# Scores of batch 0 from doubled projections in place of stacked tiles, in a Flamingo layer on eight cores

## The chip, the cores and the metric

The program runs on all 8 cores of one Trainium2 chip. Each core takes 2 of the 16 batches and every weight; no data passes between cores. The metric is the device time of the slowest core in microseconds. Times inside the profile count from the first instruction of the core that was profiled, the slowest of the eight.

## The reference, cut to what matters

```python
def attn(q, c, wq, wk, wv, wo):              # 16 heads of 16 channels, 256 tokens, 256 channels
    scores = einsum('bhqd,bhkd->bhqk', heads(q @ wq.T), heads(c @ wk.T)) / sqrt(16)
    a = softmax(where(causal, scores, -inf))
    return merge(einsum('bhqk,bhkd->bhqd', a, heads(c @ wv.T))) @ wo.T
x = x + tanh(g_xattn) * attn(layernorm(x), ctx, ...)
h = layernorm(x)                             # then a top-2 gate over 8 experts with softmax scores
for e in range(8):                           # the experts share wi and wo and differ by a rank-16 term
    out += gate[e] * (relu(h @ wi.T + bi + (h @ A[e].T) @ B[e].T) @ wo.T + bo)
x = x + tanh(g_ffn) * out
```

## The kernel before, in words

All is float32. A product is made of rounded parts: each operand is split into a high part (ScalarE copies and rounds) and a low part (VectorE or GpSimd subtracts), and TensorE adds high x high, high x low and low x high in one PSUM bank. A projection of one batch is thus 12 matmuls of 128x256 (`products`, L425).

Each engine walks one list written by hand, `STEPS`, in order; semaphores tie the engines together by the PSUM banks. `("k", 0)` is the key projection of batch 0, `xT` transposes the normalised x, `q` and `v` are the other projections, `S` the scores with queries on the partitions (only for the row maxima), `mT` the transpose of the maxima, `ST` the scores with keys on the partitions minus the maxima, followed by ScalarE's exp and GpSimd's causal mask, `AV` attention times values, `raw`, `oT` and `nT` evacuation, normalisation and transposes, `wo` the output projection, `ln2` the second layernorm (a chain of small VectorE operations), `x2T` its transpose, `lg` the gate's logits, `a`, `m1`, `m2`, `base`, `up1`, `up2` and `down` the expert layer.

For the scores all parts of a head lie stacked on the partitions: 16 rows of high, 16 of high or low, 16 of low part (`SROWS` = 48), so that one matmul gives the whole split product, and one row more of ones against the negative maxima. Two heads, at rows 0 and 64, are worked side by side. The stacks `q_stack` and `k_stack` are written by DMAs (`stack`, L348, 12 for each batch; `stack_max`, L368, for the maxima), issued by SP's queue and, for half of batch 0, by POOL's. Every `S` step ends with two causal matmuls (L528). One `S` or `ST` step serves two quads of heads; six steps of each make a batch.

```python
            for kind, part in (("k", 0), ("k", 1), ("q", 0), ("q", 1)):
                stack(sp, stacked[0], kind, 0, 0, part)
            load_weight(WI_0)
            load_weight(WI)
...
            load_weight(WB)
            stack_max(0, 0)
```

## Time and profile before

| what | us |
|---|---|
| median of 2 runs | 129.97 (129.37 to 130.57) |
| the profiled execution | 130.4 |
| its span on the slowest core | 128.7 (the eight cores: 123.3 to 128.7) |
| busy: TensorE, VectorE, ScalarE, GpSimd | 103.5, 71.7, 46.9, 44.4 |

The execution's time is 1.7 us longer than its span; what is worked out from rows of the trace is a span.

### The profile page before, as it was taken

To read this page: it belongs to the slowest core of one execution; us is meant where nothing else is said; L and a number is where in the kernel's file an instruction comes from. 1 tells how busy PE (TensorE), PEld (TensorE's weight loads), DVE (VectorE), ACT (ScalarE), POOL (GpSimd) and SP (SyncE) were. 2 spreads that over 40 slices of the span, in tenths; PEclk is the share of its full clock that TensorE was granted. 3 is DMA by queue.
4 is the path that set the end of the run, shared out by engine and by line. 5 is a ranking of instruction groups with operands and counts; after the bars stand their busy time and mean duration, and the time that the engine had idled before them with its cause. 6 is when DMAs were issued, how large, how long until landed. Compare 5 with 4: busy or idle time off the path is not lost.

```text
span 128.7 us, 2091 instructions; the slowest of 8 cores (123.3 to 128.7 us)
## 1 busy us (share of the span) xinstructions
PE 103.5 (80%) x765; PEld 81.9 (64%) x767; DVE 71.7 (56%) x193; ACT 46.9 (36%) x93; POOL 44.4 (35%) x57
## 2 busy tenths in 40 slices
PE   6909773809771699986789769999999999999991
PEld 2208772605340465554557436998999999999981
DVE  1727998206664165261152812486689899964362
ACT  3113751304100084357846433011457220256500
POOL 7214496006700025925432289000006612005500
PEclk9995999997555555599955865579999999999999
DMA  3686699999999200750000000000000000002002
GB/s 84 173 241 205 107 135 140 167 281 137 123 137 162 93 0 4 213 147 17 4 0 8 0 0 0 0 5 0 0 0 0 5 0 0 3 5 82 0 0 82
DMA packets 8298, 8.87 MB, mean 69 GB/s; under 512 B 1344, under 2 KB 7712, under 8 KB 8288
## 3 DMA queue, kind: packets, MB, share of 16 engines
q1 hardware_dynamic: 8000, 7.95, 31.1%
q0 software_dynamic: 288, 0.79, 3.8%
q8 instruction: 6, 0.10, 0.4%
q14 instruction: 4, 0.03, 0.1%
HBM read 5.00 MB, written 0.52 MB: 43 GB/s over the span
## 4 chain that ended last, share of the span: by engine, by line
PE 59%; DMA 21%; DVE 7%; ACT 5%; SPq 3%; issue 2%; POOL 1%
PE bank L425 30%; DMA q_stack<-a_lo 12%; PE bank L445 9%; DMA cin<-in_ctxT 5%; PE bank L568 5%; PE bank L550 4%; DMA q_stack<-max_row 4%; PE bank L528 2%; PE bank L524 2%; SPq L348 2%; PE bank L499 2%; ACT early L693 2%; DVE xn L779 2%; PE bank L579 2%; PE bank L585 1%
## 5 line engine op out<-in xcount | busy, mean ns | idle before, releaser
L889 DVE TENSOR_REDUCE neg_max<-bank 128x2 f32<-128x512 f32 (+1 forms) x24 | 15.3, 686 | 18.1 <-PE bank L528 18.1
L982 POOL TENSOR_SCALAR_AFFINE_SELECT early<-early 128x256 f32<-128x256 f32 (+1 forms) x24 | 11.4, 485 | 27.2 <-ACT early L693 26.7
L987 POOL TENSOR_TENSOR h_lo<-late,h_hi 128x512 fp32r<-128x512 f32 x7 | 9.5, 1357 | 32.6 <-DVE h_hi L934 32.6
L717 ACT ACTIVATE late<-bank,bi_sb 128x256 f32<-128x256 f32 x32 | 12.9, 474 | 17.3 <-PE bank L425 16.5
L693 ACT ACTIVATE early<-bank 128x512 f32<-128x512 f32 x24 | 13.0, 593 | 14.9 <-PE bank L550 14.9
L524 PE MATMUL bank<-k_stack,q_stack 48*128 48x128 f32 (+1 forms) x64 | 9.3, 402 | 9.5 <-DMA q_stack<-a_lo 3.8
L524 PEld LDWEIGHTS bank<-k_stack,q_stack 48*128 48x128 f32 x64 | 7.0, 275 | 13.2 <-issue 12.0
L550 PE MATMUL bank<-q_stack,k_stack 49*128 49x256 f32 (+1 forms) x64 | 8.3, 365 | 2.3 <-ACT early L693 1.7
L568 PE MATMUL bank<-early,v_ones 128*32 128x128 f32 (+1 forms) x128 | 9.3, 448 | 0.8 <-POOL early L982 0.8
L550 PEld LDWEIGHTS bank<-q_stack,k_stack 49*128 49x128 f32 x64 | 5.8, 233 | 6.4 <-issue 6.4
L425 PE MATMUL bank<-a_hi,wb_hi 128*128 128x256 f32 x32 | 9.2, 286 | 0.3 <-DVE a_lo L924 0.3
L445 PE MATMUL bank<-w_hi,h_hi 128*128 128x256 f32 x32 | 9.2, 289 | 0.1
L425 PE MATMUL bank<-xT_hi,wi_hi 128*128 128x256 f32 x32 | 9.3, 290 | 0.0
L445 PE MATMUL bank<-w_lo,h_hi 128*128 128x256 f32 x32 | 9.0, 282 | 0.0
L445 PE MATMUL bank<-w_hi,h_lo 128*128 128x256 f32 x32 | 9.0, 282 | 0.0
L425 PE MATMUL bank<-a_hi,wb_lo 128*128 128x256 f32 x32 | 9.0, 281 | 0.0
L425 PE MATMUL bank<-xT_hi,wi_lo 128*128 128x256 f32 x32 | 9.0, 281 | 0.0
L425 PE MATMUL bank<-xT_lo,wi_hi 128*128 128x256 f32 x32 | 9.0, 281 | 0.0
L425 PE MATMUL bank<-a_lo,wb_hi 128*128 128x256 f32 x32 | 9.0, 281 | 0.0
L930 DVE TENSOR_TENSOR late<-late 128x512 f32<-128x512 f32 x8 | 6.0, 754 | 5.1 <-ACT late L717 3.9
L528 PE MATMUL bank<-causal,ident_b 128*128 128x256 bf16 (+1 forms) x24 | 8.2, 438 | 0.0
L568 PEld LDWEIGHTS bank<-early,v_ones 128*32 128x32 f32 x128 | 4.7, 147 | 5.1 <-issue 3.1
(150 smaller groups left out, 244.6 us busy)
## 6 DMA issues: line engine op xcount, KB each, us to landing
late<-in_wiT SPq DMA_DIRECT2D x2, 512.0 KB, 11.3
late<-in_w2T SPq DMA_DIRECT2D x1, 1024.0 KB, 7.1
xin<-in_x SPq DMA_DIRECT2D x2, 256.0 KB, 5.6
cin<-in_ctxT SPq DMA_DIRECT2D x2, 256.0 KB, 7.8
k_stack<-a_hi SPq DMA_DIRECT2D x4, 128.0 KB, 12.7
q_stack<-a_hi SPq DMA_DIRECT2D x4, 128.0 KB, 14.3
late<-in_bT SPq DMA_DIRECT2D x1, 512.0 KB, 15.5
out<-late SPq DMA_DIRECT2D x4, 128.0 KB, 1.7
```

The costliest lines, as they stand in the source:

```text
L425: last = mm(dst, lhs[a](i), rhs[b](i), start=first, stop=True, skip_group_check=True)
L445: last = mm(dst, a[:, slot, t * P:(t + 1) * P], w2[w][:, c, :], start=(c == 0 and k == 0 and t < banks), stop=True, skip_group_check=True)
L524: mm(ps_of(both[m])[:, n * width:(n + 1) * width], q_stack[b][rows, 4 * i + j, q0:q0 + P], k_stack[b][rows, 4 * i + j, 0:width], start=(n ...
L528: mm(edge, ident_b[:], causal[:].to_broadcast([P, len(heads), P]), start=False, stop=True, skip_group_check=True).then_inc(full[nth(fill)[ ...
L550: last = mm(ps_of(both[m])[:, n * width:(n + 1) * width], k_stack[b][rows, 4 * i + j, k0:k0 + P], q_stack[b][rows, 4 * i + j, SEQ - width: ...
L568: last = mm(ps[HSLOT * j:HSLOT * (j + 1), c0 + kt * P:c0 + SEQ], v_ones[:, v0:v0 + HSLOT], src, start=(kt == 0), stop=(kt == 1), skip_grou ...
L693: nc.scalar.activation(probs[:, u % PSLOTS, part, :], ps_of(fill)[:], ACT.Exp, scale=SCALE).then_inc(taken[nth(fill)[0]], 1)
L717: last = nc.scalar.activation(dst[:, i, :], ps[:, i * SEQ:(i + 1) * SEQ], ACT.Relu, bias=bi_sb[:, c:c + 1])
L889: v.tensor_reduce(neg_max[:, b, i, m, h0:h0 + n, min(part, 1)], ps_of(fill)[:].rearrange("p (n w) -> p n w", w=width), AX.X, ALU.max, nega ...
L930: v.tensor_tensor(hidden[:, n % HSLOTS], relu1[:, n % 2], relu2[:, n % 2], ALU.add).then_inc(hidden_ready, 1)
L982: p_.affine_select(out=blk, in_=blk, pattern=[[0, n], [1, P]], compare_op=ALU.is_ge, fill=0.0, base=0, channel_multiplier=-1).then_inc(mas ...
L987: p_.tensor_tensor(h_lo[:, slots_of(n), :], hidden[:, n % HSLOTS], h_hi[:, slots_of(n), :], ALU.subtract).then_inc(h_ready, 1)
```

## The change

The projections `q` and `k` of batch 0 use weights in which each head channel stands twice, side by side, so that a head fills 32 rows and four heads a tile; each is two blocks of 12 matmuls (`project_twice`). On their way out of PSUM the keys become high part on even rows and low part on odd ones (`k2_hi_lo`, by a sign per row), the queries `q2` and `q2_lo`. A score is then two matmuls on 32 rows, one with `q2`, one with `q2_lo`. Steps `("sc", 0, n, k)` make the `S` scores of pair n and the `ST` scores of pair k together (a pair is two heads; either may be None), in `score`; the maxima enter the `ST` bank pair by a matmul of the maxima, broadcast, with the identity. The doubled weights are written by two strided copies and two strided subtractions each; batch 1 uses the plain weights, split again (`split_again`, `again_lo`). The batch 0 stacks and their 12 + 4 DMAs (and 2 of ones) go; batch 1 keeps its stacks. On SP's queue all of `wi` and `bT` are now loaded ahead of the stacks, and `w2T` behind them. The two `warm` steps go. The order of the steps is new, and `oT` and `nT` of batch 1 stand behind `("up1", 0, 0)`.

```diff
 STEPS = [
-    ("k", 0), ("xT", 0), ("half", 0, "q"), ("q", 0), ("lo", 0, "q"), ("k", 1), ("half", 0, "v"), ("v", 0),
-    ("half", 1, "v"), ("xT", 1), ("half", 1, "q"), ("q", 1), ("lo", 1, "q"), ("v", 1), ("warm", 0, 2),
-
-    ("S", 0, 0, 0), ("S", 0, 0, 1), ("S", 0, 0, 2), ("S", 0, 1, 0), ("mT", 0, 0), ("S", 0, 1, 1), ("S", 0, 1, 2),
-
-    ("S", 1, 0, 0), ("ST", 0, 0, 0), ("S", 1, 0, 1), ("mT", 0, 1), ("ST", 0, 0, 1), ("S", 1, 0, 2), ("ST", 0, 0, 2),
-    ("S", 1, 1, 0), ("ST", 0, 1, 0), ("mT", 1, 0), ("AV", 0, 0), ("AV", 0, 2), ("raw", 0, 0), ("S", 1, 1, 1),
-    ("ST", 0, 1, 1), ("S", 1, 1, 2), ("ST", 0, 1, 2),
-
-    ("mT", 1, 1), ("ST", 1, 0, 0), ("AV", 0, 1), ("AV", 0, 3), ("raw", 0, 1), ("ST", 1, 0, 1), ("ST", 1, 0, 2),
-    ("oT", 0, 0), ("oT", 0, 1), ("nT", 0), ("ST", 1, 1, 0), ("wo", 0), ("ln2", 0), ("AV", 1, 0), ("AV", 1, 2),
-    ("raw", 1, 0), ("ST", 1, 1, 1), ("ST", 1, 1, 2), ("warm", 1, 2), ("AV", 1, 1), ("x2T", 0), ("AV", 1, 3),
-
-    ("lg", 0), ("first", 0), ("raw", 1, 1), ("a", 0), ("oT", 1, 0), ("oT", 1, 1), ("second", 0), ("base", 0, 0),
-    ("base", 0, 1), ("m1", 0), ("nT", 1), ("m2", 0),
-
-    ("up1", 0, 0), ("wo", 1), ("ln2", 1), ("up1", 0, 1), ("base", 0, 2), ("up2", 0, 0), ("up2", 0, 1),
-    ("up1", 0, 2), ("base", 0, 3), ("x2T", 1), ("up1", 0, 3), ("up2", 0, 2), ("lg", 1), ("first", 1), ("a", 1),
+    ("k", 0, 0), ("k", 0, 1), ("xT", 0), ("q", 0, 0), ("q", 0, 1), ("k", 1),
+
+    ("sc", 0, 0, None), ("v", 0), ("sc", 0, 1, None), ("xT", 1), ("lo", 0, "q"), ("sc", 0, 2, None), ("q", 1),
+    ("sc", 0, 3, 0), ("lo", 1, "q"), ("v", 1), ("sc", 0, 4, 1), ("sc", 0, 5, 2), ("AV", 0, 0), ("sc", 0, 6, 3), ("sc", 0, 7, 4),
+    ("AV", 0, 2), ("raw", 0, 0), ("sc", 0, None, 5), ("S", 1, 0, 0), ("sc", 0, None, 6), ("AV", 0, 1), ("S", 1, 0, 1),
+    ("sc", 0, None, 7), ("S", 1, 0, 2), ("mT", 1, 0), ("S", 1, 1, 0), ("AV", 0, 3), ("raw", 0, 1), ("S", 1, 1, 1),
+    ("oT", 0, 0), ("oT", 0, 1), ("S", 1, 1, 2), ("nT", 0), ("mT", 1, 1), ("ST", 1, 0, 0), ("wo", 0), ("ln2", 0),
+    ("ST", 1, 0, 1), ("ST", 1, 0, 2), ("x2T", 0), ("ST", 1, 1, 0), ("AV", 1, 0), ("lg", 0), ("first", 0), ("AV", 1, 2),
+    ("raw", 1, 0), ("a", 0), ("ST", 1, 1, 1), ("second", 0), ("base", 0, 0), ("ST", 1, 1, 2), ("base", 0, 1), ("m1", 0),
+    ("AV", 1, 1), ("AV", 1, 3), ("raw", 1, 1), ("m2", 0),
+
+    ("up1", 0, 0), ("oT", 1, 0), ("oT", 1, 1), ("up1", 0, 1), ("up2", 0, 0), ("nT", 1), ("base", 0, 2), ("up2", 0, 1), ("wo", 1),
+    ("ln2", 1), ("up1", 0, 2), ("base", 0, 3), ("up1", 0, 3), ("x2T", 1), ("up2", 0, 2), ("lg", 1), ("first", 1), ("a", 1),
     ("down", 0, 0), ("up2", 0, 3), ("down", 0, 1), ("second", 1), ("m1", 1), ("down", 0, 2), ("base", 1, 0),
     ("bias", 0), ("down", 0, 3),
...
+    if kind == "ST" and b == 0:
+        return (4, 5)
+    if kind == "S":
+        return (order_of(fill) % 3,)
+    if kind == "ST":
+        return (4 + order_of(fill) % 2,)
+    if kind in ("k", "q") and b == 0:
...
+
+
+        wv, wo = (pair(n, DK, D) for n in ("wv", "wo"))
+        wq1, wk1 = (pair(n, DK, D) for n in ("wq1", "wk1"))
         ab, wb = pair("ab", DK, NAG), pair("wb", 1, FF)
         wi, w2 = pair("wi", DK, FF), pair("w2", CHUNKS, D)
+
+
+        wq, wk = ([part[:, at:at + 4, :].rearrange("p (n a) c -> p n (a c)", n=DK) for part in w2] for at in (0, 4))
         bi_sb = sb("bi_sb", [P, CHUNKS], F32)
         bo2 = sb("bo2", [P, D], F32)
...
             load_weight(AB)
-            sp.wait_ge(consts, 1)
-            for b in range(NB):
-                for m in range(DK):
-                    row = 64 * m + SROWS
-                    sp.dma_start(k_stack[b][row:row + 1, :, :].bitcast(F32), ones).then_inc(ones_stacked, 16)
-            for kind, part in (("k", 0), ("k", 1), ("q", 0), ("q", 1)):
-                stack(sp, stacked[0], kind, 0, 0, part)
             load_weight(WI_0)
             load_weight(WI)
+            load_weight(WB)
             for part in range(2):
                 for m in range(DK):
-                    stack(sp, stacked[1], "k", 1, m, part)
-            for part in range(2):
-                for m in range(DK):
-                    stack(sp, stacked[1], "q", 1, m, part)
-            load_weight(WB)
-            stack_max(0, 0)
-            stack_max(0, 1)
-            load_weight(W2)
+                    stack(sp, "k", m, part)
+            sp.wait_ge(consts, 1)
+            for m in range(DK):
+                row = 64 * m + SROWS
+                sp.dma_start(k_stack[row:row + 1, :, :].bitcast(F32), ones).then_inc(ones_stacked, 16)
...
-            stack_max(1, 1)
+            for part in range(2):
+                for m in range(DK):
+                    stack(sp, "q", m, part)
+            load_weight(W2)
+            stack_max(0)
+            stack_max(1)
             for n in range(NB * T):
                 sp.wait_ge(out_ready, n + 1)
...
                     return last
+            def twice(part, n, m, i):
+
+                return part[:, n, (GROUPS * m + i) * P:(GROUPS * m + i + 1) * P]
+
+            def project_twice(kind, m):
+
+                ps = ps_of((kind, 0, m))
+                w, src = (wq, (xT_hi, xT_lo)) if kind == "q" else (wk, (c_hi, c_lo))
+                wait_free(pe, (kind, 0, m))
+                pe.wait_ge(w_lo, (WQ if kind == "q" else WK) + 1)
+                pe.wait_ge(xT_hi_ready if kind == "q" else c_hi_ready, 1)
+                for n_parts, parts in enumerate((RIGHT_HI, RIGHT_LO)):
+                    if n_parts == 1:
+                        if kind == "q":
+                            wait_taken(pe, ("xT", 0))
+                        else:
+                            pe.wait_ge(c_lo_ready[0], 1)
+                    for i in range(GROUPS):
+                        for n in range(DK):
+                            for a, b in parts:
+                                last = mm(ps[:, i * SEQ:(i + 1) * SEQ], twice(w[a], n, m, i), src[b][:, n, 0:SEQ],
+                                          start=(i == 0 and n == 0 and (a, b) == (0, 0)), stop=True, skip_group_check=True)
+                return last
...
+            def score(n, k):
+
+                if k is not None:
+                    wait_free(pe, ("ST", 0, k))
+                    wait_taken(pe, ("S", 0, k))
+                    quad, j0 = heads_of(k)
+                    both = pair_of(("ST", 0, k))
+                    for j in range(2):
+                        for t in range(T):
+                            dst = both[:, j, P * t:P * (2 * t + 1)].rearrange("p (a c) -> p a c", c=P)
+                            mm(dst, max0[:, quad, j0 + j, t:t + 1].to_broadcast([P, P]), ident_r[:].unsqueeze(1).to_broadcast([P, t + 1, P]),
+                               start=(t == 0), stop=False, skip_group_check=True)
+                if n is not None:
+                    wait_free(pe, ("S", 0, n))
+                    if n == 0:
+                        wait_taken(pe, ("k", 0, 0))
+                        wait_taken(pe, ("q", 0, 0))
+                    if n == 2:
+                        wait_taken(pe, ("k", 0, 1))
+                        wait_taken(pe, ("q", 0, 1))
+                for stage in range(4):
+                    t, low = divmod(stage, 2)
+                    for j in range(2):
+                        for name, x in (("S", n), ("ST", k)):
+                            if x is None:
+                                continue
+                            quad, j0 = heads_of(x)
+                            row = 32 * (j0 + j)
+                            rows = slice(row, row + 32)
+                            at = slice(P * t, P * (2 * t + 1))
+                            q, kk = q2_lo if low else q2, k2_hi_lo
+                            dst = pair_of((name, 0, x))[:, j, :]
+                            if name == "S":
+                                last = mm(dst[:, at], q[rows, quad, P * t:P * (t + 1)], kk[rows, quad, 0:P * (t + 1)],
+                                          start=(stage == 0), stop=False, skip_group_check=True)
+                            else:
+                                at = slice(0, SEQ) if t == 0 else slice(SEQ, 3 * P)
+                                last = mm(dst[:, at], kk[rows, quad, P * t:P * (t + 1)], q[rows, quad, P * t:SEQ],
+                                          start=False, stop=(stage == 3), skip_group_check=True)
+                                if stage == 3 and j == 1:
+                                    last.then_inc(full[nth(("ST", 0, k))[0]], 1)
+                if n is not None:
+                    for j in range(2):
+                        edges = pair_of(("S", 0, n))[:, j, :].rearrange("p (a c) -> p a c", c=P)[:, ::2, :]
+                        last = mm(edges, ident_b[:], causal[:].to_broadcast([P, 2, P]), start=False, stop=True, skip_group_check=True)
+                    last.then_inc(full[nth(("S", 0, n))[0]], 1)
+
             def step(s):
                 kind, b = s[0], s[1]
...
+                if n in (WK, WQ):
+                    copy(into_half(dst[0], 0), from_stage(stage))
+                    copy(into_half(dst[0], 1), from_stage(stage)).then_inc(w_hi, 1)
+                    return
                 copy(dst[0][:], stage).then_inc(w_hi, 1)
+
+            def split_again(n):
+
+                copy((wq1 if n == WQ else wk1)[0][:], weights[n][2]).then_inc(w1_hi, 1)
...
+                if kind == "sc":
+                    if s[3] is not None:
+                        quad, j0 = heads_of(s[3])
+                        u = turn(0, quad)
+                        if s[3] == 0:
+                            act.wait_ge(w_lo, AB + 1)
+                        wait_full(act, ("ST", 0, s[3]))
+                        dst = probs[:, u, j0 * 3 * P:(j0 + 2) * 3 * P].rearrange("p (j t) -> p j t", j=2)
+                        nc.scalar.activation(dst, pair_of(("ST", 0, s[3])), ACT.Exp, scale=SCALE).then_inc(taken[nth(("ST", 0, s[3]))[0]], 1)
+                    return
+                if kind in ("k", "q") and b == 0:
+                    m = s[2]
+                    wait_full(act, s)
+                    if kind == "k":
+                        if m == 0:
+                            act.wait_ge(signs_known, 1)
+                        nc.scalar.activation(k2_signed[:, GROUPS * m:GROUPS * (m + 1), :], halves(ps_of(s)), ACT.Copy,
+                                             scale=sign[:]).then_inc(k_hi_ready, 1)
+                    else:
+                        copy(q2[:, GROUPS * m:GROUPS * (m + 1), :], halves(ps_of(s))).then_inc(q_hi_ready, 1)
...
-                if s == ("q", 0):
+                if s == ("k", 0, 1):
                     split_context(1)
+                    split_again(WK)
+                if s == ("q", 0, 0):
                     split_weight(WV)
+                    split_again(WQ)
                 if s == ("k", 1):
                     split_weight(WO)
                     split_weight(AB)
-                if s == ("S", 0, 0, 0):
+                if s == ("q", 1):
                     split_weight(WI_0)
-                if s == ("mT", 0, 0):
+                if s == ("sc", 0, 4, 1):
                     split_weight(WI)
-                if s == ("mT", 0, 1):
+                if s == ("sc", 0, 6, 3):
                     split_weight(WB)
                 if s == ("wo", 0):
                     split_weight(W2)
...
+            def again_lo(n):
+                hi, lo = wq1 if n == WQ else wk1
+                dve.wait_ge(w1_hi, 1 if n == WK else 2)
+                v.tensor_tensor(lo[:], weights[n][2], hi[:], ALU.subtract).then_inc(w1_lo, 1)
...
+                if kind == "sc":
+                    if s[2] is not None:
+                        fill = ("S", 0, s[2])
+                        quad, j0 = heads_of(s[2])
+                        wait_full(dve, fill)
+                        for t in range(T):
+                            last = v.tensor_reduce(max0[:, quad, j0:j0 + 2, t], pair_of(fill)[:, :, P * t:P * (2 * t + 1)],
+                                                   AX.X, ALU.max, negate=True)
+                        last.then_inc(taken[nth(fill)[0]], 1)
+                    return
+                if kind in ("k", "q") and b == 0:
+                    m, ps = s[2], ps_of(s)
+                    groups = slice(GROUPS * m, GROUPS * (m + 1))
+                    dve.wait_ge(k_hi_ready if kind == "k" else q_hi_ready, m + 1)
+                    if kind == "k":
+                        ins = v.scalar_tensor_tensor(out=k2_hi_lo[:, groups, :], in0=halves(ps), scalar=odd[:, 1:2],
+                                                     in1=k2_signed[:, groups, :], op0=ALU.mult, op1=ALU.add)
+                    else:
+                        ins = v.tensor_tensor(q2_lo[:, groups, :], halves(ps), q2[:, groups, :], ALU.subtract)
+                    ins.then_inc(taken[nth(s)[0]], 1)
+                    return
+                if kind in ("half", "q", "v", "mT", "ST", "AV", "raw", "up1", "base", "down"):
...
             normalise(xin, TILES[0], xn_ready)
+            context_lo(0)
+            dve.wait_ge(consts, 1)
+            link(v.tensor_reduce(odd[:], ident[:].rearrange("p (r c) -> p c r", c=2), AX.X, ALU.add))
+            v.tensor_tensor(sign[:], odd[:, 0:1], odd[:, 1:2], ALU.subtract).then_inc(signs_known, 1)
             dve.wait_ge(x_loaded[1], 16)
             statistics(xin, TILES[1])
             for s in STEPS:
-                if s == ("q", 0):
+                if s == ("q", 0, 0):
+                    again_lo(WK)
                     context_lo(1)
                     first_guess(TILES[1])
                     cubic(TILES[1])
-                if s == ("k", 1):
                     newton(TILES[1])
                     normalise(xin, TILES[1], xn_ready)
...
+                if kind == "sc":
+                    if s[3] is not None:
+                        quad, j0 = heads_of(s[3])
+                        wait_taken(pool, ("ST", 0, s[3]))
+                        heads = probs[:, turn(0, quad), j0 * 3 * P:(j0 + 2) * 3 * P].rearrange("p (j t) -> p j t", j=2)
+                        for at in (0, SEQ):
+                            blk = heads[:, :, at:at + P]
+                            p_.affine_select(out=blk, in_=blk, pattern=[[0, 2], [1, P]], compare_op=ALU.is_ge, fill=0.0,
+                                             base=0, channel_multiplier=-1).then_inc(masked, 1)
+                    return
...
+            p_.tensor_copy(ident_r[:], ident[:])
             p_.tensor_copy(ident_b[:], ident[:]).then_inc(consts, 1)
             p_.memset(v_ones[:], 1.0).then_inc(consts, 1)
             split_weight(WK)
             split_weight(WQ)
             split_weight(WV)
-            for part in range(2):
-                stack(pool, [None, others_stacked], "k", 0, 1, part)
-            for part in range(2):
-                stack(pool, [None, others_stacked], "q", 0, 1, part)
             split_weight(WO)
             split_weight(AB)
             split_weight(WI_0)
-            split_weight(WI)
             for s in STEPS:
-                if s == ("ST", 0, 1, 0):
+                if s == ("sc", 0, 5, 2):
+                    split_weight(WI)
+                if s == ("sc", 0, None, 6):
                     split_weight(WB)
                 if s == ("x2T", 0):
                     split_weight(W2)
```

## Rows read from the trace of the kernel before

**Rows 1.** One line of the page: TensorE's granted clock in 40 slices, in tenths.
```profile
PEclk9995999997555555599955865579999999999999
```
**Rows 2.** The chain that ended last, in order of time: start us, us, what.
```profile
9.56 2.52 PE bank L425 x12
...
27.62 15.03 DMA q_stack<-a_lo
...
42.79 1.12 PE bank L524 x8
43.91 0.97 PE bank L528 x2
...
66.80 2.90 PE bank L425 x12
...
76.84 1.05 PE bank L499 x4
...
79.32 4.14 PE bank L425 x18
...
89.22 8.30 PE bank L425 x66
...
106.66 1.42 PE bank L425 x12
```
**Rows 3.** PE in order of time: S and causal, then S, causal, ST, AV, oT; last AV at half clock.
```profile
28.90 0.66 PE L524 MATMUL bank<-k_stack,q_stack 48*128 48x128 f32 x8 [3.74 <-DMA q_stack<-h_lo]
29.50 0.60 PE L528 MATMUL bank<-causal,ident_b 128*128 128x512 bf16 x2
30.03 0.50 PE L524 MATMUL bank<-k_stack,q_stack 48*128 48x256 f32 x4
...
54.84 0.50 PE L524 MATMUL bank<-k_stack,q_stack 48*128 48x256 f32 x4
55.27 0.39 PE L528 MATMUL bank<-causal,ident_b 128*128 128x256 bf16 x2
55.59 0.51 PE L550 MATMUL bank<-q_stack,k_stack 49*128 49x256 f32 x4
...
59.85 1.51 PE L568 MATMUL bank<-early,v_ones 128*32 128x256 f32 x32
...
63.24 1.09 PE L579 MATMUL bank<-ident,cin 128*128 128x128 f32 x8
...
69.63 2.38 PE L568 MATMUL bank<-early,v_ones 128*32 128x256 f32 x32
```
**Rows 4.** POOL in order of time: the low part of the q weights.
```profile
11.17 1.41 POOL L972 TENSOR_TENSOR wq_lo<-early,wq_hi 128x512 fp32r<-128x512 f32 x1 [4.10 <-ACT wq_hi L643]
```
**Rows 5.** DVE in order of time: preparation of batch 1, maxima, then the end of the second layernorm of batch 0.
```profile
14.20 0.68 DVE L790 TENSOR_TENSOR c_lo<-cin,c_hi 128x512 fp32r<-128x512 f32 x1
...
18.27 2.59 DVE L779 TENSOR_SCALAR xn<-xin,moments,norm 128x256 f32<-128x256 f32 x2
...
34.85 1.29 DVE L889 TENSOR_REDUCE neg_max<-bank 128x4 f32<-128x512 f32 x2 [1.25 <-PE bank L528]
...
73.69 0.91 DVE L779 TENSOR_SCALAR xn<-late,moments,norm 128x256 f32<-128x256 f32 x2
```
**Rows 6.** ACT, one pair of exps in order of time.
```profile
45.64 1.09 ACT L693 ACTIVATE early<-bank 128x512 f32<-128x512 f32 x2 [9.88 <-PE bank L550]
```
**Rows 7.** Busy time by stretch: us, PE, PEld, DVE, ACT, POOL (x instructions), PEclk, DMA, GB/s.
```profile
42.80:54.40 11.60, 11.60 (x78) 7.18 (x82) 5.16 (x8) 5.43 (x11) 5.62 (x9) 0.50 0.20 52
54.40:64.60 10.20, 7.44 (x97) 4.81 (x87) 3.21 (x7) 6.74 (x13) 4.58 (x11) 1.00 0.22 64
...
74.90:85.10 10.20, 9.77 (x63) 7.75 (x64) 3.20 (x12) 1.84 (x5) 5.46 (x3) 0.50 0.01 2
```
**Rows 8.** Stack DMAs: queue, count, KB each, median us from issue to landing.
```profile
q_stack<-a_lo SPq DMA_DIRECT2D x2, 128.0 KB, 15.0
...
q_stack<-h_lo POOLq DMA_DIRECT2D x1, 128.0 KB, 9.9
```

227 lines of the change are left out of this document (127 added, 100 removed).

## The prediction, made before the changed kernel ran

> **What bounds the kernel now.** I read the clock line first, then the chain, then the stretches, then TensorE's own order, then the engines that feed it. TensorE is busy for 103.5 of 128.7 us, but from slice 10 to 27 mostly at its lower level [rows 1]. The chain shows why it starts its score work late: the last stack of batch 1 is underway for 15.03 us and lands at 42.66, and only then does TensorE run without a break [rows 2]. Before that its S steps of batch 0, from 28.90 on [rows 3], had to wait for stacks as well. From 89.22, when `up1` of batch 0 starts, nearly every piece of the chain is a matmul, at full clock [rows 2]. So the end is where TensorE reaches 89.22, plus 39.5 us (128.7 - 89.2). I therefore move two things: that moment, and the length of the tail.
>
> **1. Until the first score.** The first k projection waits for the context and starts at 9.56 in both kernels; it took 2.52 us at half clock, and 1.42 at full [rows 2]. Now there are two blocks for k and two for q. One and a half blocks cool, the rest at full clock (full from slice 5 on [rows 1]): k ends near 14.2, the transposes of xT and ScalarE's copy bring 15.5, q ends at 18.5, k of batch 1 at 19.9. The two extra blocks cost 2.8 us of TensorE. The doubled weights' copies and subtractions double the work on ScalarE and GpSimd, but the subtraction for q ends at 12.6 today and is 1.41 long [rows 4]; one more of it and one more copy end near 14.7, ahead of q at 15.5, and those for k lie before the first projection. I cost this at nothing, covered by the k projections; if strided access doubled its price, 17.5, it would cost 2 us. VectorE ends later than TensorE: `newton` and `normalise` of batch 1 now come, with one more weight subtraction, ahead of `q2_lo`. From `c_lo` at 14.20 to the end of xn at 20.86 this chain took 6.7 us, with 0.69 of other work in it and up to 2.6 us of stalls (the two xn operations took 2.59 where two later ones take 0.91) [rows 5]. Started at 16.9 it ends at 20.2 to 22.9, one subtraction more gives 21 to 23.6; I take 22.0 for the first score, against 28.90 [rows 3]. TensorE idles some 2 us there.
>
> **2. The price of a score step.** Rows at full clock: four S matmuls and two causal ones from 54.84 to 55.59, 0.75, of which the causal pair 0.32; eight of 128 columns with their causal pair 1.13 (28.90 to 30.03); four ST 0.45 to 0.5; two AV steps 1.51 [rows 3]. A small score matmul costs 0.075 (128 columns) to 0.107 (256), 0.09 on average. No row shows 32-row matmuls, four groups at once. Bounds: as today's, 16 x 0.09 = 1.45 us for a step with both S and ST, or half of it, 0.72, if twice as many rows run side by side; I take 1.0, between them, since no row favours either end. A maxima matmul has a full 128-row stationary like those of the projections: 0.118 each (1.42 / 12), four are 0.47. Causal 0.32. A double step is 1.8 (bounds 1.5 to 2.3), an S-only one 0.72 + 0.32 = 1.05, an ST-only one 0.72 + 0.47 = 1.2. Eight pairs make 5 x 1.8 + 3 x 1.05 + 3 x 1.2 = 15.8 us, where S and ST of batch 0 took 5.3 + 3.3 at that clock. So the change adds 7 us of TensorE here, and 2.8 above, to be paid from stretches in which it waited for DMAs.
>
> The Trainium skill ("TensorEngine Tiling (Array Packing)", Key Properties) says that a change of tiling mode drains TensorE; every score step goes from 128 rows to 32 and back. In the rows the causal pair between S and ST takes 0.32, where two dense matmuls of 256 columns take 0.24, so two changes cost 0.08 [rows 3]; 22 changes are 0.9 us, half of it in my terms already. The Trainium skill's "TensorE: Matmul & The Clock Gate" (Measured speedup vs the span model) gives 3.07x for four 32-row tiles at once; by that the 16 matmuls, 1.28 us in series at 0.08 each, would take 0.4 us, and the five double steps would be 3 us shorter. No row here shows it.
>
> **3. First score to the end of v of batch 1.** Three S-only steps 3.15, one double 1.8, three projections 4.3, a transpose 0.45, waits for xT and `again_lo` 1.2: 10.9, so 32.9.
>
> **4. To the end of `wo` of batch 0.** Four double steps 7.2, three ST-only 3.6, four AV steps 3.0, S of batch 1 in six steps 2 x 1.13 + 4 x 0.75 = 5.3, oT 1.1 [rows 3], nT 0.5, two mT 0.4, one ST 0.5, `wo` 1.42: 23.0. Waits: twice a double step follows a double step, and the ST bank pair (4 and 5) comes free only after an exp of 768 elements, some 0.8 us by 1.09 for two of 512 [rows 6]; the causal matmuls cover 0.3, so 0.6 each. `mT` of batch 1 stands right behind its last S step, so it waits for 1.29 us of maxima [rows 5]: 1.4 with what is queued behind it, the next S. The second mT and nT wait some 1.8 for VectorE. Sum of waits 4.4. End of `wo`: 32.9 + 27.4 = 60.3, against 69.70 [rows 2]. All this is at full clock, which is the greatest choice I make. For it: from 54.4 to 64.6 the same mixture of S, ST and AV, with TensorE busy 7.4 of 10.2 us, kept the full clock; against it: from 42.8 to 54.4 S, ST and causal matmuls without a gap did not win it back [rows 7]. The changed kernel comes to its scores with projections between them, at full clock, hence the first row is nearer.
>
> **5. To `up1`.** `ln2` follows: from the end of `wo` at 69.70 to xn at 74.60 it took 4.9 us [rows 2, 5]. Before, AV and ST steps lay beside it; now two ST steps do (1.2 us), and TensorE idles. x2T at 65.2. Before, x2T (76.84) to `up1` (89.22) was 12.4 us, to 85.1 at half clock [rows 2, 7]. The new order adds three AV steps (1.2 at half [rows 3], 0.75 and 0.75), three ST (2.1) and takes oT and nT out (2.1): 15.0, so `up1` starts at 80.2.
>
> **6. The tail.** oT and nT of batch 1 now lie in it: 1.1 + 0.5. And between `wo` and x2T of batch 1 only 2.84 us of matmuls are left (`up1`, `base`, `up1`: 24 x 0.118), where there were 5.7, against 4.9 for ln2: 2.0 us of new waiting. 39.5 + 3.6 = 43.1.
>
> **Stacks of batch 1.** Their DMAs are fewer and issued after `wi` and `bT`. The last is issued near 33; with 9.9 to 15.0 us to landing [rows 8] it is there at 43 to 48, and the first S of batch 1 stands near 44: I take no wait, 3.5 us at worst. The maxima's DMAs of batch 1 have over 5 us; the other edits (banks, `max0`, masks of the same size, warm steps gone) end beside other work.
>
> **Sum.** 80.2 + 43.1 = 123.3, against 128.7: 5.4 less, of which 9.0 before `up1` is gained and 3.6 behind it lost. The profiled execution, 130.4, would be 125.0; it lies 0.4 above the median, so 124.6 to 125.0 there. I say 125.0.
>
> **Rivals.** (a) The clock falls in the score work. At half clock S of eight with causal takes 2.1 for 1.13 [rows 2], AV 1.2 for 0.75, `wo` 2.90 for 1.42, and part 4 grows by some 16 us of work less 3 of waits. If half of it is hit, the time is 131.5, if all, 138. It decides from 40% of part 4 on: there the gain of 5.4 is spent. Chance 0.16. (b) The feeding is slower: the strided splits and VectorE's stalls delay the first score to 24, 32-row matmuls cost as much as today's (5 x 0.45) and part of the drain is real. 2 + 2.3 + 1 = 5.3: 130.3, no change. A full drain, taken as the 0.07 us by which the causal pair outlasts the start of what follows it (0.39 busy, 0.32 apart [rows 3]), is 1.5 us for 22 changes. (This is where the Trainium skill's rule on tiling modes, named in part 2, would act.) Chance 0.22. (c) Four groups run side by side (5 x 0.3 less) and the clock comes back earlier around x2T (half of 76.84 to 85.1 saved, 3 us): 120.5. (The Trainium skill's figure for four row tiles, named in part 2, points this way.) Chance 0.14. (d) The DMA wait is not removed but moved: S of batch 1 waits 3.5 us for its stacks, 128. Chance 0.06. The forecast as it stands, 122 to 128: 0.42.
>
> **Numbers.** A measurement tells 2% (127.4 to 132.6 is no change). Faster: most of the forecast, all of (c) and some of (d), 0.56. Slower: most of (a), 0.15. The rest 0.29. The range goes from 119, inside (c), to 133, inside (a).
>
> **What would show it.** First S matmul near 22, `wo` of batch 0 ending near 60, `up1` of batch 0 near 80, the distance from there to the end near 43; full clock until about 62; double score steps of 1.8 us; an idle TensorE of 3 us ahead of x2T of batch 0 and 2 ahead of that of batch 1. Score steps over 3 us at half clock would make it wrong.

## The result, and the profile after

The changed kernel is slower: 141.18 us (median of 11 runs, 140.05 to 141.91) against 130.51 for the kernel before on the same chips (10 runs), a ratio of 1.089 (95% interval 1.084 to 1.094). The forecast was 125.0 with a range of 119 to 133, so the time lies outside it and on the other side. The profiled execution took 140.85 us, its slowest core 139.1. Medians are over all executions; ratios leave out the slow ones, in which one die ran disturbed or which lie over 1.5% above the kernel's fastest, and where none is given below too few others were left, or the kernel computes something else.

The page of the kernel after, engines, slices and chain (the clock line answers to [rows 1]):

```profile
PE 115.2 (83%) x885; PEld 96.3 (69%) x885; DVE 74.8 (54%) x203; ACT 52.0 (37%) x93; POOL 46.1 (33%) x58
...
PEclk9965599955599999955955555699998569999999
...
PE 68%; DVE 15%; ACT 5%; issue 4%; DMA 3%; POOL 3%; SPq 0%
```

No stack DMA is left in the chain, where one of 15.03 us stood in [rows 2]: the change does what it says. The time went elsewhere. I cut the span at the marks that the prediction named. All times are us; the last mark is the end of the span.

| stretch | predicted | after, core 3 | after, core 0 | last repair, core 0 |
|---|---|---|---|---|
| start to first score (part 1) | 22.0 | 26.75 | 25.8 | 21.3 |
| to the end of `wo` of batch 0 (parts 3, 4) | 38.3 | 44.4 | 44.1 | 37.6 |
| to x2T of batch 0 (part 5) | 4.9 | 4.7 | 9.6 | 5.3 |
| to `up1` of batch 0 (part 5) | 15.0 | 17.2 | 16.3 | 11.0 |
| to the end (part 6) | 43.1 | 46.0 | 43.0 | 43.1 |
| span | 123.3 | 139.1 | 138.8 | 118.3 |

Core 3 is the slowest; core 0 is typical of cores 1, 2, 5 and 6 as well. The last column is the best kernel of the experiments, told at their end. The 15.8 us by which core 3 misses the prediction are 4.8 + 6.1 - 0.2 + 2.2 + 2.9.

**The start.** Chain of the kernel after, core 3, in order of time: start us, us, what; `...` marks left-out rows, here and below. It answers to the first rows of [rows 2] and to [rows 4, 5].

```profile
5.57 2.15 ACT w_hi L755 x2
7.79 4.01 POOL w_lo L1152 x2
11.90 5.47 PE psum L542 x24
...
19.50 1.71 DVE wk_lo L936
...
23.40 1.13 DVE norm L915
24.55 0.69 DVE norm L916
25.27 0.74 DVE xn L920 x2
26.01 0.61 DVE q_lo L1008
...
26.75 0.72 PE psum L579 x8
```

An `L` with a number is a line of the changed kernel. Read from top to bottom, TensorE first waits for GpSimd (the k projections start at 11.90, not 9.56), runs both k blocks at half clock (24 matmuls in 5.47), and then, its own work done at 23.42, waits 3.33 us for a VectorE that prepares batch 1 ahead of `q2_lo`.

**The scores.** TensorE of the kernel after, core 3, in order of time: a double step at full clock from the first to the last row, which answers to [rows 3]; then the gap to the next.

```profile
40.62 0.62 PE L556 MATMUL psum<-ident_r,max 128*128 128x128 f32 x4
41.16 0.32 PE L579 MATMUL psum<-k_hi_lo,q 32*128 32x128 f32 x1
41.17 0.38 PE L583 MATMUL psum<-q,k_hi_lo 32*128 32x256 f32 x1
...
41.82 0.39 PE L590 MATMUL psum<-causal,ident_b 128*128 128x256 bf16 x2
43.11 0.73 PE L556 MATMUL psum<-ident_r,max 128*128 128x128 f32 x4 [0.90 <-ACT early L789]
```

The four maxima matmuls take 0.54, the 16 small ones 0.66 (41.16 to 41.82), the causal pair 0.39: 1.59 in all, less than the 1.8 forecast. The row groups do run side by side: the first matmuls of `S` and `ST` start within 0.01 us of each other, and in a step with `ST` alone 8 small matmuls take 0.60 (53.15 to 53.75 on this core), hardly less than 16 in a double step.

**The wait for the second layernorm.** VectorE, then GpSimd, then TensorE of the kernel after, all on core 0, in order of time.

```profile
72.89 0.16 DVE L908 SCALAR_TENSOR_TENSOR norm<-norm 128x2 f32<-128x2 f32 x1
...
74.52 4.43 DVE L916 SCALAR_TENSOR_TENSOR norm<-norm 128x2 f32<-128x2 f32 x1
78.98 0.74 DVE L920 TENSOR_SCALAR xn<-late,moments,norm 128x256 f32<-128x256 f32 x2
```

```profile
74.44 4.50 POOL L1155 TENSOR_TENSOR w_lo<-late,w_hi 128x2048 fp32r<-128x2048 f32 x1
```

```profile
79.54 1.09 PE L615 MATMUL psum<-ident,xn 128*128 128x128 f32 x4 [6.96 <-DVE xn L920]
```

An operation on two numbers per partition takes 0.16 us in one row and 4.43 in another. It ends at 78.95 and GpSimd's subtraction of W2 at 78.94: VectorE stood still for all of it. Nothing in the code makes it wait. TensorE then idled 6.96 us. In the kernel before the same subtraction (4.53 us, from 75.83) started after xn had ended at 74.60 [rows 5]; on core 3 of the kernel after as well (76.26), so its wait there is only 1.61.

**The clock.** Stretches of the kernel after, core 3, with the columns of [rows 7]. A granted clock of 1.00 is TensorE's upper level (2.4 GHz), 0.50 its lower one (1.2 GHz); a mean in between is a mixture in time.

```profile
26.80:46.90 20.10, 18.84 (x173) 15.23 (x174) 8.93 (x17) 7.55 (x10) 7.06 (x8) 0.75 0.70 93
46.90:71.20 24.30, 20.92 (x186) 14.45 (x184) 11.85 (x22) 8.90 (x14) 6.97 (x14) 0.82 0.09 29
69.20:75.90 6.70, 3.87 (x22) 3.19 (x21) 4.15 (x16) 4.62 (x7) 2.53 (x6) 0.50 0.01 2
75.90:93.10 17.20, 17.16 (x131) 13.15 (x131) 5.53 (x20) 5.04 (x11) 7.68 (x8) 0.60 0.01 1
93.10:139.00 45.90, 41.58 (x316) 40.39 (x314) 27.87 (x81) 15.05 (x37) 9.01 (x7) 0.93 0.04 13
```

The granted clock means 0.75 and 0.82 in the first two rows, 0.60 and 0.93 in the last two, where the forecast had 1.00, 1.00, about 0.7 and 1.00. From the first score on it fell four times on this core, and each fall comes after idle time: 3.33 us ahead of the first score, and the waits in brackets here, ahead of the two maxima transposes of batch 1 and of x2T of batch 1.

```profile
58.54 0.27 PE L647 MATMUL psum<-ident,neg_max 128*16 128x128 f32 x1 [1.36 <-DVE neg_max L1064]
...
68.03 0.28 PE L647 MATMUL psum<-ident,neg_max 128*16 128x128 f32 x1 [1.43 <-DVE c_lo L926]
...
105.07 0.67 PE L615 MATMUL psum<-ident,xn 128*128 128x128 f32 x4 [1.48 <-DVE xn L920]
```

The waits of 1.27 and 1.61 us ahead of the last ST step and of x2T of batch 0 lie in the stretch from 69.2 to 75.9, where the clock is down already and stays down; on core 0 it had come back by then and fell again in the wait of 6.96. The waits of 0.90 and 0.59 after the exps brought no fall on this core. From 75.9 to 93.1 TensorE is busy all the time and most of it at half clock, work that [rows 2, 7] held too, in part.

### The profile page after: what moved, and what is told of

The parts are those of the page before. It is cut to its first block, busy times and chain, and to the rows that moved or that the text cites. A ratio compares the mean times of both kernels' runs of the same rounds, so it can differ in the third digit from the quotient of the medians.

```text
span 139.1 us, 2323 instructions; the slowest of 8 cores (135.6 to 139.1 us)
## 1 busy us (share of the span) xinstructions
PE 115.2 (83%) x885; PEld 96.3 (69%) x885; DVE 74.8 (54%) x203; ACT 52.0 (37%) x93; POOL 46.1 (33%) x58
## 4 chain that ended last, share of the span: by engine, by line
PE 68%; DVE 15%; ACT 5%; issue 4%; DMA 3%; POOL 3%; SPq 0%
PE psum L465 26%; PE psum L485 9%; PE psum L680 6%; PE psum L542 4%; PE psum L579 3%; PE psum L556 3%; DMA early<-in_wkT 3%; POOL w_lo L1152 3%; PE psum L636 3%; PE psum L583 2%; PE psum L640 2%; PE psum L615 2%; PE psum L691 2%; DVE neg_max L1064 2%; PE psum L662 2%
## 5 line engine op out<-in xcount | busy, mean ns | idle before, releaser
L855 ACT ACTIVATE late<-psum,bi_sb 128x256 f32<-128x256 f32 x32 | 13.0, 472 | 19.8 <-PE psum L465 19.7
L1105 DVE TENSOR_TENSOR late<-late 128x512 f32<-128x512 f32 x8 | 5.8, 723 | 10.7 <-ACT late L855 9.6
L465 PE MATMUL psum<-xT_hi,wi_hi 128*128 128x256 f32 x32 | 10.0, 312 | 0.0
L485 PE MATMUL psum<-w_hi,h_hi 128*128 128x256 f32 x32 | 9.8, 305 | 0.1
L485 PE MATMUL psum<-w_lo,h_hi 128*128 128x256 f32 x32 | 9.6, 299 | 0.0
L485 PE MATMUL psum<-w_hi,h_lo 128*128 128x256 f32 x32 | 9.5, 298 | 0.0
L465 PE MATMUL psum<-xT_hi,wi_lo 128*128 128x256 f32 x32 | 9.5, 298 | 0.0
L465 PE MATMUL psum<-xT_lo,wi_hi 128*128 128x256 f32 x32 | 9.5, 298 | 0.0
L465 PE MATMUL psum<-a_hi,wb_hi 128*128 128x256 f32 x32 | 9.4, 293 | 0.0
L465 PE MATMUL psum<-a_lo,wb_hi 128*128 128x256 f32 x32 | 9.1, 285 | 0.0
L465 PE MATMUL psum<-a_hi,wb_lo 128*128 128x256 f32 x32 | 9.1, 285 | 0.0
## 6 DMA issues: line engine op xcount, KB each, us to landing
late<-in_bT SPq DMA_DIRECT2D x1, 512.0 KB, 10.2
```

The lines of the kernel that those rows point to most:

```text
L465: last = mm(dst, lhs[a](i), rhs[b](i), start=first, stop=True, skip_group_check=True)
L485: last = mm(dst, a[:, slot, t * P:(t + 1) * P], w2[w][:, c, :], start=(c == 0 and k == 0 and t < banks), stop=True, skip_group_check=True)
L855: last = nc.scalar.activation(dst[:, i, :], ps[:, i * SEQ:(i + 1) * SEQ], ACT.Relu, bias=bi_sb[:, c:c + 1])
```

## The experiments

Each was run beside the kernel before; the third column is its median less that of the kernel before beside it. Zero matmuls are matmuls of zeros into a bank that nobody reads.

| kernel | us | minus before | first score to `wo` | `wo` to x2T | x2T to `up1` | `up1` to the last matmul |
|---|---|---|---|---|---|---|
| the change | 141.18 | +10.7 | 44.1 to 44.7 | 4.7 to 9.6 | 16.1 to 19.9 | 40.2 to 43.4 |
| plain_split | 140.33 | +10.2 | 39.8 to 44.8 | 4.7 to 9.6 | 16.0 to 20.3 | 40.3 |
| dve_order | 139.30 | +9.2 | 44.6 to 46.2 | 5.2 to 9.3 | 18.8 to 20.1 | 40.3 |
| tail_back | 141.51 | +11.4 | 40.5 to 44.7 | 5.2 to 9.6 | 18.1 to 22.2 | 38.3 to 38.5 |
| warm_gaps | 136.97 | +6.8 | 37.8 to 41.0 | 4.7 to 5.3 | 11.1 to 20.2 | 40.3 |
| w2_wait | 140.13 | +10.4 | 44.1 to 45.7 | 4.7 to 5.4 | 14.9 to 17.1 | 40.2 to 43.4 |
| warm_w2 | 128.31 | -1.4 | 37.8 to 42.2 | 4.7 to 5.3 | 11.1 to 11.4 | 40.3 to 41.8 |
| before_warm | 130.54 | +0.8 | 38.3 to 45.3 | 5.5 to 7.3 | 9.2 to 9.4 | 36.5 to 36.8 |
| first_w2 | 135.91 | +6.5 | 37.9 to 42.2 | 4.7 to 5.3 | 15.0 to 17.1 | 40.2 to 43.4 |
| ln2_w2 | 135.81 | +6.4 | 40.5 to 44.7 | 5.2 to 5.4 | 11.0 to 17.1 | 40.2 to 43.3 |
| all_fixes | 125.79 | -3.9 | 37.7 to 42.0 | 4.6 to 5.3 | 13.0 to 13.3 | 38.6 to 38.7 |
| fixes2 | 124.82 | -4.6 | 37.7 to 41.8 | 5.2 to 5.3 | 11.0 to 11.1 | 40.2 to 41.8 |

The ranges are over the eight cores of the profiled execution. The kernel before has 40.3 to 45.6, 5.5 to 7.3, 9.2 to 12.5 and 36.5 to 36.8 in these columns.

**1. Is it the strided splits?** In plain_split the two copies of a weight stand end to end and not side by side, so the splits read and write whole rows. The interleaving of the channels is left out by this, and its scores are of other channels; sizes and counts are the same.

```diff
-                    copy(into_half(dst[0], 0), from_stage(stage))
-                    copy(into_half(dst[0], 1), from_stage(stage)).then_inc(w_hi, 1)
+                    copy(dst[0][:, :, 0:D], stage)
+                    copy(dst[0][:, :, D:2 * D], stage).then_inc(w_hi, 1)
```

> The changed kernel, but the two copies and two subtractions of each doubled weight read and write without strides (the interleaving of the channels is left out, so the scores are of other channels; sizes and counts are the same). Theory A (the loss is late feeding, half clock after gaps, and an exposed second layernorm of batch 1): the k projection starts at 9.6 to 10 instead of 11.90, the first score comes 2.3 us earlier, and the time falls by 2 to 4 us of the 141.2, to a ratio near 1.06. Theory B (the added matmuls themselves are the path): TensorE still has 115 us of work, the ratio stays at 1.07 or more and the freed time turns up as waits later.

Measured: 140.33 us (4 runs: 138.56, 138.81, 141.85, 145.83). ScalarE and GpSimd of plain_split, core 1, in order of time:

```profile
5.82 1.15 ACT L755 ACTIVATE w_hi<-early 128x512 fp32r<-128x512 f32 x2 [3.74 <-DMA early<-in_wkT]
```

```profile
7.05 2.69 POOL L1153 TENSOR_TENSOR w_lo<-early,w_hi 128x512 fp32r<-128x512 f32 x2 [3.35 <-ACT w_hi L755]
```

A copy costs 0.58 where it cost 1.07, a subtraction 1.35 where the four strided ones took 7.67, so 1.92 each. The first k matmul moves from 10.4 to 11.9 to 8.6 to 9.8, and the first score to 22.4 to 25.4. The strided price is real and worth about 2 us at the start. The two lower runs give it back in the time (138.56 and 138.81 against 141.18), as theory A said; the median of all four doesn't, and four runs don't decide it. On core 1 the clock from the first score to `wo` still means 0.81, so most of the loss stays.

**2. Is it the order on VectorE?** dve_order puts the preparation of batch 1 behind `q2_lo`.

```diff
                     context_lo(1)
+                if s == ("k", 1):
                     first_guess(TILES[1])
```

> The changed kernel with the first guess, Newton step and normalisation of batch 1 on VectorE moved behind q2_lo. Theory A: the first score starts at 23.4 to 24 instead of 26.75, the gap ahead of it goes and the clock does not fall at 28; time falls by 2.5 to 5 us (ratio 1.05 to 1.07). Theory B: the first score is earlier but x of batch 1 is later by as much, no more than 1 us.

Measured: 139.30 us, ratio 1.069 (1.057 to 1.082). VectorE of dve_order, core 3:

```profile
21.31 0.69 DVE L1008 TENSOR_TENSOR q_lo<-psum,q 128x512 fp32r<-128x512 f32 x1 [0.25 <-ACT q L755]
...
22.19 0.98 DVE L900 TENSOR_SCALAR norm<-moments 128x2 f32<-128x2 f32 x1
```

`q_lo` no longer waits for the batch 1 chain, and from the first k matmul to the first score it takes 10.4 to 11.4 us in place of 13.9 to 14.8. So 3.5 us are gained at the start, and the gap ahead of the first score is gone. But the wait comes back behind it: on core 3 TensorE idles 1.09 us ahead of the score matmuls at 27.63 and 2.51 ahead of the `q` projection of batch 1 at 31.19, the clock is down from 30.3 to 37.0 (0.50), and first score to `wo` is no shorter. That part of theory A, that the clock would not fall there, missed. The time gives back only some 1.5 us, as x2T to `up1` is also at half clock nearly throughout (18.8 to 20.1).

**3. Is it the tail?** tail_back puts `oT` and `nT` of batch 1 earlier and 36 matmuls between `wo` and x2T of batch 1.

```diff
-    ("up1", 0, 0), ("oT", 1, 0), ("oT", 1, 1), ("up1", 0, 1), ("up2", 0, 0), ("nT", 1), ("base", 0, 2), ("up2", 0, 1), ("wo", 1),
-    ("ln2", 1), ("up1", 0, 2), ("base", 0, 3), ("up1", 0, 3), ("x2T", 1), ("up2", 0, 2), ("lg", 1), ("first", 1), ("a", 1),
+    ("up1", 0, 0), ("up1", 0, 1), ("nT", 1), ("up2", 0, 0), ("wo", 1), ("ln2", 1), ("base", 0, 2), ("up2", 0, 1),
+    ("up1", 0, 2), ("base", 0, 3), ("x2T", 1), ("up1", 0, 3), ("up2", 0, 2), ("lg", 1), ("first", 1), ("a", 1),
```

(`oT` of batch 1 and `base` 1 of batch 0 stand ahead of `up1` there.)

> The changed kernel with oT of batch 1 ahead of up1 of batch 0 and more matmuls between wo and x2T of batch 1 (36 instead of 24). Theory A: the tail from up1 of batch 0 to the end, 46.0 us now against 39.5 before, falls to about 41, the clock does not fall near 106, and the time falls by 3 to 4 us (ratio 1.06). Theory B: only the order changes, so less than 1.5 us.

Measured: 141.51 us, ratio 1.084 (1.067 to 1.102). The tail is 38.3 where it was 40.3, and x2T to `up1` 2 us longer. The order of the tail is worth nothing that can be told: what leaves it comes back in front. The same with the clock held, x2T to `up1` and the tail together: 13.0 + 38.6 in all_fixes, 11.0 + 40.3 in fixes2.

**4. The clock, and the stall, alone and together.** warm_gaps puts matmuls of zeros (`keep_warm`, 128x512 in bfloat16, into a free bank) where TensorE waits: 10 ahead of the first score, 5 ahead of the first maxima transpose of batch 1, 11 around the last ST step ahead of x2T of batch 0, 5 ahead of x2T of batch 1.

```diff
-    ("ST", 1, 0, 1), ("ST", 1, 0, 2), ("x2T", 0), ...
+    ("ST", 1, 0, 1), ("warm", 1, 5, ("mT", 1, 1)), ("ST", 1, 0, 2), ("warm", 1, 6, ("mT", 1, 1)), ("x2T", 0), ...
```

> The changed kernel with matmuls of zeros in five of its gaps: 10 ahead of the first score, 5 ahead of the first mT, 5 and 6 around the last ST step before x2T of batch 0, 5 ahead of x2T of batch 1. Theory A: the clock stays at its upper level from about 18 on through most of the score work and does not fall at 59, 70 and 106; half clock now covers about 40 us of which some 30 should go; time falls by 6 to 9 us (ratio 1.03). Theory B: the clock rises but the matmuls were hidden behind waits, less than 2 us.

Measured: 136.97 us (4 runs, 134.79 to 138.81). First score to `wo` is 37.8 to 37.9 on cores 0 to 5: the 6 us are back. But x2T to `up1` is worse there. TensorE of warm_gaps, core 0:

```profile
69.77 0.41 PE L620 MATMUL psum<-ident,xn 128*128 128x128 f32 x2 [0.78 <-DVE xn L925]
74.18 0.69 PE L620 MATMUL psum<-ident,xn 128*128 128x128 f32 x2 [4.00 <-DVE xn L925]
```

With the scores quicker, W2's subtraction now falls between the two halves of xn: the stall has moved, not gone, and a gap of 4.00 us in the middle of x2T costs the clock. On cores 6 and 7 it missed, and their matmuls end at 122 in place of 128 to 130. w2_wait keeps the subtraction back instead:

```diff
                 if s == ("x2T", 0):
+                    pool.wait_ge(xn2_ready, T)
                     split_weight(W2)
```

> The changed kernel; GpSimd waits for xn of batch 0 (second layernorm) before it takes the low part of w2. Theory C (new: on seven of the eight cores a VectorE operation on two elements a row lasts 4.43 us while that subtraction runs, and x2T of batch 0 comes at 79.5 instead of 75.9): the 7 us gap of TensorE ahead of x2T shrinks to under 3 us on all cores, the half-clock stretch behind it starts later or is shorter, and the time falls by 3 to 5 us (ratio 1.055 to 1.065). Rival: the slowest core is one without that stall (the profiled core 3 was), so the time falls by less than 1.5 us.

Measured: 140.13 us (5 runs, 137.35 to 141.96) against 129.73. VectorE and GpSimd of w2_wait, core 0:

```profile
72.80 0.62 DVE L916 SCALAR_TENSOR_TENSOR norm<-norm 128x2 f32<-128x2 f32 x1
```

```profile
72.77 1.22 POOL L1175 TENSOR_SCALAR_AFFINE_SELECT early<-early 128x512 f32<-128x512 f32 x2 [1.00 <-ACT early L831]
74.54 4.53 POOL L1155 TENSOR_TENSOR w_lo<-late,w_hi 128x2048 fp32r<-128x2048 f32 x1 [0.55 <-DVE xn L920]
```

L916 takes 0.62 where it took 4.43, and no core has a wait of over 5.4 from `wo` to x2T. That shows the stall's cause: only the moment of GpSimd's work was changed. The 0.62 are the same thing in small: it ends at 73.42, when the first of two masks (1.22 for both, from 72.77) must be about done. The Trainium skill ("SBUF — State Buffer", SBUF: two separate sides) says that VectorE and GpSimd share a pair of ports as an exclusive lock, held for a whole instruction, so that the other blocks fully; the rows agree (4.43 beside 4.50, ending together). By itself it gives almost nothing in the median: core 3 of the kernel after had no stall and took 139.1 all the same, so some core stays as slow (core 7, 138.4, in w2_wait). Both together:

> The changed kernel with both the matmuls of zeros in the gaps and the wait of w2_wait. Theory A with C: all cores keep the full clock from 18 on, spans of 123 to 126 on all, time 127 to 129 (ratio 0.98). Rival (the effects are one and the same gap): as warm_gaps alone, 136.97, less 1.

Measured: 128.31 us (10 runs), ratio 0.990 (0.982 to 0.998), within 2% of the kernel before. Alone the two gave 3.9 and 0.3 us of the 10.7; together 12.1. They are links of one chain: filling the gaps makes `wo` end earlier, which puts W2's subtraction into the middle of xn, and holding the subtraction back leaves the gaps in which the clock falls. Stretches of warm_w2, core 0:

```profile
25.00:62.80 37.80, 33.25 (x361) 24.07 (x361) 20.68 (x39) 15.58 (x24) 14.06 (x21) 1.00 0.44 68
68.10:79.20 11.10, 11.10 (x131) 8.81 (x131) 5.98 (x20) 4.93 (x11) 7.30 (x7) 1.00 0.02 4
```

The second row has the matmuls of 75.90 to 93.10 in the kernel after: 131 of each, 11.10 us in place of 17.20. Nothing but the clock (1.00, 0.60) lies between them: TensorE is busy for 11.10 of 11.10 us and for 17.16 of 17.20.

**5. Would that have helped the kernel before?** before_warm adds 16 zero matmuls ahead of its first score and 14 in its stack wait.

```diff
-    ... ("v", 1), ("warm", 0, 2),
+    ... ("v", 1), ("warm", 0, 16),
-    ... ("S", 0, 1, 2),
+    ... ("S", 0, 1, 2), ("warm", 0, 14),
```

> The kernel before with 14 more matmuls of zeros ahead of its first score and 14 ahead of the S steps of batch 1, both in waits for stacks. If half clock in the score work is what the old kernel lost, not the waits for stacks: full clock from 28 to 64, the stretch from 42.8 to 54.4 takes 4 us less, ratio 0.96 to 0.97. Rival: what is won stands again before the next DMA or ScalarE's exp, ratio 0.99 or more.

Measured: 130.54 us, ratio 1.010 (0.997 to 1.023): no gain. Stretch from first score to `wo` on core 5, the best one:

```profile
26.40:64.70 38.30, 32.32 (x251) 18.94 (x254) 17.45 (x30) 17.51 (x32) 16.29 (x23) 0.81 0.46 85
```

251 matmuls in 38.3 us at 0.81, the other cores 38.3 to 45.3: these two fillings don't hold the clock between the stacks. warm_w2 does 361 there, five of them of zeros, in 37.8 at 1.00. So the new structure pays only with its clock held. How fast the kernel before would be with its own clock held throughout was not measured, so how much of the later gain is the structure's and how much the clock's stays open.

**6. Which gap costs what?** Both kernels keep the wait of w2_wait; first_w2 has only the ten zero matmuls ahead of the first score, ln2_w2 only the eleven around the last ST step ahead of x2T.

> The changed kernel with W2's subtraction behind the second layernorm, and ten zero matmuls only ahead of the first score. If the fall at about 28 us is what costs S to wo its 6 us, that distance goes from 44 to 38 to 40 and the time to 134 to 136, with x2T to up1 unchanged at 16 to 17. Rival: the falls behind it (mT waits near 57 and 66) each cost their share by themselves, so this one fill gives 2 us at most: 138.

Measured: 135.91 us, ratio 1.049 (1.037 to 1.061).

> The changed kernel with W2's subtraction behind the second layernorm, and zero matmuls only around the last ST step ahead of x2T of batch 0 (5 and 6). If the half-clock stretch from about 71 to 91 us comes only from the wait for that layernorm, x2T to up1 takes 11.1 us in place of 16 to 20 and the kernel ends 5 to 6 us below the changed one: 134 to 136. S to wo stays at 44. Rival: the clock is already down when wo starts and stays down however x2T is fed: no gain beyond the 1 us of w2_wait, 139 to 140.

Measured: 135.81 us (6 runs, 134.11 to 136.73) against 129.38. Stretches of first_w2, core 4, then of ln2_w2, core 1, from the first score to `wo` and from x2T to `up1`:

```profile
25.50:63.40 37.90, 32.27 (x356) 23.67 (x358) 20.69 (x39) 15.65 (x24) 14.07 (x21) 1.00 0.43 68
68.60:84.70 16.10, 16.09 (x130) 12.48 (x131) 5.18 (x20) 5.00 (x11) 7.27 (x7) 0.64 0.01 2
```

```profile
25.80:70.20 44.40, 39.28 (x356) 28.94 (x356) 20.68 (x39) 15.68 (x24) 14.05 (x21) 0.81 0.36 58
75.40:86.50 11.10, 11.08 (x131) 8.80 (x131) 6.04 (x20) 4.91 (x11) 7.31 (x7) 1.00 0.01 3
```

Each filling repairs its own stretch and leaves the other. On these cores the first is worth 6.5 us, the second 5.0. Neither is safe alone. In first_w2 the other cores still need 39.7 to 42.2 for the first stretch: on five of them the clock falls again around the wait of 1.36 us ahead of the first maxima transpose, and on cores 0 and 5 in the double steps already, after one of 0.89. In ln2_w2 cores 0 and 2 need 14.1 and cores 3 and 5 still 17.1 for the second. Both first theories held in the medians and on the core shown; but for first_w2 the 38 to 40 that it asked stands on two cores only, and its rival (each fall costs a share of its own) holds on the other six.

**7. All repairs.** all_fixes takes warm_w2 (with 3 and 4 zero matmuls around the first two scores in place of the 10, and 2 ahead of x2T of batch 1), dve_order and the tail of tail_back, has the two copies of the doubled weights in runs of 16 columns, and moves the low parts of batch 1's plain weights to GpSimd. fixes2 keeps the change's own tail, with 5 ahead of x2T of batch 1, and adds five zero matmuls ahead of the second maxima transpose.

```diff
-            return part.rearrange("p n (m h r c) -> p (n m) h r c", m=DK, r=HD, c=2)[:, :, :, :, c]
+            return part.rearrange("p n (m h c r) -> p (n m) h r c", m=DK, r=HD, c=2)[:, :, :, :, c]
...
-    ("oT", 0, 0), ("oT", 0, 1), ("S", 1, 1, 2), ("nT", 0), ("mT", 1, 1), ...
+    ("oT", 0, 0), ("oT", 0, 1), ("S", 1, 1, 2), ("nT", 0), ("warm", 1, 5, ("oT", 0, 1), 6), ("mT", 1, 1), ...
```

> warm_w2 and more: the doubled weights in runs of 16 columns instead of alternating ones (writes without strides), the low parts of the plain wk and wq on GpSimd instead of VectorE, the normalisation of batch 1 behind q2_lo, oT and nT of batch 1 ahead of up1 of batch 0. If the feeding counts once the clock is held: first score by 23 and 3 to 5 us less than warm_w2, 123 to 125. Rival (VectorE's work is only moved behind the first score): no more than 1 us less.

Measured: 125.79 us (4 runs, 122.71 to 129.06), ratio 0.980 (0.950 to 1.009), so whether it is faster isn't settled.

> All repairs, with oT and nT of batch 1 where the change put them, and five more zero matmuls ahead of the second maxima transpose of batch 1, where some cores of all_fixes still lost their clock (a wait of 1.41 us). The plain tail order costs 40.3 against 38.7 but x2T to up1 takes 11.1 against 13.0, so the fast cores end as in all_fixes, and the cores that lost the clock gain 1 to 4 us: 123 to 125, ratio 0.95 to 0.97 to the kernel before. Rival: other gaps (1.1 ahead of AV, 1.0 ahead of wo of batch 1) then drop the clock on some core, and the slowest core stays at 126.

Measured: 124.82 us (6 runs, 122.18 to 128.83), ratio 0.956 (0.943 to 0.968): faster than both kernels. Stretches of fixes2, core 0 (first score to `wo`, x2T to `up1`, `up1` to the last matmul):

```profile
21.30:58.90 37.60, 34.97 (x371) 24.88 (x370) 22.41 (x48) 15.58 (x25) 15.06 (x23) 1.00 0.46 75
...
64.20:75.20 11.00, 10.99 (x129) 8.70 (x130) 6.01 (x20) 4.86 (x11) 7.31 (x7) 1.00 0.02 4
75.20:115.50 40.30, 39.58 (x321) 37.76 (x320) 27.89 (x80) 15.15 (x37) 9.01 (x7) 1.00 0.02 8
```

Full clock in all three, and in the 5.3 us between the first two. Seven cores end their span at 117.7 to 120.4; core 7 lost its clock in the scores, from 37.1 to 47.3, after a wait of 0.90 us, and took 124.0, so the rival is not dead: now and then another gap still drops it.

## Why the prediction was wrong, point by point

**What bounds the kernel.** Right: the stacks were what TensorE waited for, and without them it does not.

**Part 1, the first score: wrong by 4.8 us.** Two choices failed. "I cost this at nothing" for the splits: strided, a copy cost 1.07 for 0.58 and a subtraction 1.92 for 1.35, and the start of the k projections moved from 9.56 to 11.90. The text had named this price, but as something that lies before the first projection and is covered there; GpSimd had no cover. And the VectorE chain was put at an end of 21 to 23.6, with 22.0 taken: it ended at 26.62. It began at 19.50 and not 16.9, as the k projections started late and ran at half clock to their end (2.6 us); it lasted 6.5 and not 5.1, near the upper end that the text allowed, by stalls beside GpSimd (`wk_lo` 1.71, where another such subtraction takes 0.68; L915 1.13 and L916 0.69, where L908 takes 0.16; 1.4 us); and `q_lo` behind it, 0.61, stood in no term. TensorE idled 3.33, not 2.

**Part 2, the price of a score step: better than forecast.** 1.59 for 1.8. The 16 small matmuls took 0.66, below even the lower bound of 0.72, where the text has 1.28 as the price in series: a factor of 1.9. A step with ST alone took 1.26 (52.49 to 53.75) for 1.2, so the gain lies in the double steps, and the maxima matmuls were dearer than forecast (0.54 for 0.47). (The Trainium skill, "TensorE: Matmul & The Clock Gate", Measured speedup vs the span model, has 3.07 for four row tiles with 512 columns; the trace falls short of it but goes the same way.) The drain by which rival (b) would act can't be seen apart: whatever it costs is within the 1.59.

**Parts 3 and 4: the step that failed.** "All this is at full clock, which is the greatest choice I make." With the clock held the two take 37.6 on core 0 of fixes2, against 10.9 + 27.4 = 38.3; the waits of 0.90 and 0.59 after the exps were forecast at 0.6 each. At the clock granted they take 44.1 to 44.7. This is the mechanism of rival (a), with 0.16 too low a chance; its size is not (a)'s, as the two parts grew by 6.1 us over the forecast where (a) had 13 for a full hit. Its reason was wrong too: the text asked only whether projections between the scores would bring the clock up, and set it against the mixture of 54.4 to 64.6 [rows 7]. It never asked what its own idle times (2 us ahead of the first score, 1.4 and 1.8 in the transposes) would do to a clock already up. It named those waits, priced them at their own length, and left out the clock they drop: the step that failed is this term, put at nothing here and in parts 5 and 6. Of the 15.8 us that core 3 lies above the forecast, 4.8 are the late first score and 11.2 (6.1, 2.2 and 2.9) stretches in which the clock was down longer than forecast.

**Part 5: the wait of 4.9 right on core 3 (4.7), wrong on five cores (9.6).** There GpSimd's 4.5 us subtraction of W2 came into VectorE's chain. It stayed at the same place of the list, and so I did not cost it; but with the ST steps of batch 1 moved behind x2T, the list reaches it earlier against the layernorm. Of the 15.0 to `up1` some four were for half clock; it became 16.1 to 19.9, and 11.0 once it was held.

**Part 6: right.** 43.1 forecast, 43.0 on core 0, where the clock held; 46.0 on core 3, where it fell once more after 1.48 us of waiting ahead of x2T of batch 1 (2.0 forecast). That wait is 1.50 on core 0 too, half a microsecond under its term, so agreement to 0.1 us is in part luck.

**Stacks of batch 1: right.** The first S of batch 1 started at 51.52 without a wait.

**Rivals.** The mechanism of (a) is what happened, together with the first half of (b); neither reaches the time by its own sum (138 and 130.3), nor did any other. Of (c), the row groups ran side by side in the kernel after too, and the full clock around x2T came only with the repairs. (d) did not occur. Not foreseen in any: the stall beside W2's subtraction.

What stays open: why a fall follows one gap of 1.3 to 1.5 us, or even of 0.9, and not another of the same length on another core. The repairs show that the clock stays up where such gaps are filled, not which gap is harmless. Nor is a gap needed for every fall. In warm_w2, core 0, the clock is down here, with no idle time over 0.4 us in the 14 us ahead; the last work before it was the gate's logits (`lg`), matmuls of 8 columns.

```profile
94.00:97.40 3.40, 3.40 (x17) 3.40 (x17) 3.09 (x11) 0.38 (x1) 1.27 (x1) 0.50 0.00 0
```

## What to carry to other kernels

Price an idle TensorE twice: its own length, and the next stretch at half clock if the clock falls behind it; here core 3 idled 9.0 us in five gaps (3.33, 1.36, 1.43, 1.27, 1.61), and the two stretches around them took 13 us more than in fixes2 with the clock held (44.4 for 37.6, 17.2 for 11.0). When steps are reordered, look also at what GpSimd does beside VectorE's small operations: here a long two-input subtraction belonged behind the layernorm, not in it. And repair such links together, as one alone may show nothing on the slowest core.

## What was not expected of the hardware

A SCALAR_TENSOR_TENSOR on 128x2 elements lasted 4.43 us beside a GpSimd operation of 4.50. A TENSOR_SCALAR on 128x2, with one tensor as input, also stretched, to 0.98 us in dve_order, beside a GpSimd subtraction (1.27 us, to 23.15) with which it ended. Reading columns 8 apart, as the splits of the doubled weights do, costs ScalarE 1.07 us for 0.58. That stayed so in fixes2 (2.14 for two, from 5.06 on), where the result is written in runs of 16 columns but the source still read 8 apart; so for ScalarE it is the read. GpSimd's subtraction went from 1.92 to 1.46 there (2.91 for two, from 7.29 on); its second input, the high part, is read in runs as well, so the runs pay there, and whether by the read or the write isn't shown.
